# One fused transformer block: scores and row maxima one group ahead, the causal mask partly in the packed products, values of attention 2 in twos

## The chip, the cores and the metric

One core of a Trainium2 chip. The metric is the device time of one execution in microseconds, the median of several runs. The profile is of one further execution.

## What is computed

Eight sequences of 128 tokens with 128 features go through four layers, with two residual additions (fp32):

```python
x = x + attn1(cond(x))          # attn1: 16 heads of 64, no mask; cond: 3 shared + 2 of 4 picked expert MLPs, mixed by a gate
x = x + ffn(cond2(x))           # cond2: adapter of the sequence's language + layernorm
# ffn:  x = x + attention2(layernorm(x)); x = x + moe(layernorm(x))
# attention2: 16 heads of 8, causal:
att = einsum('bhqd,bhkd->bhqk', q, k) / sqrt(8)
att = where(tril, att, -inf); att = softmax(att)
# moe: 8 experts, the 2 best by the router's softmax, weights renormalised, gelu
```

## The kernel before, in words

All work is written out by hand for five engines, each with its own queue; semaphores tie them. A prologue computes the shared and picked experts (`up`, `down`) for half of the sequences and part of the other half, and then q, k and v of attention 1 for sequence 0 (`project(0, 0..5)`). Then come 14 steps. In step s (`at_step`) seven stages work on different sequences: `pn` = s+1 is projected for attention 1, `n1` = s gets scores and exponentials of attention 1, `c1` = s-1 its transposed probabilities, values and output projection, `a` = s-2 the adapter, the norm and q, k, v of attention 2, `n2` = s-4 scores and exponentials of attention 2, `c2` = s-5 its values, `r` = s-6 the second norm and the router. The mixture of experts is spread over steps 7 to 13. `up` and `down` of the last sequences lie in the slots 0 to 6.

A step has four slots g = 0..3, one for each group of four heads, and an end. TensorE's order in a slot is: `transpose_probs(0, c1, g)`, `score1(n1, g)`, the adapter's transpose (g = 0), `project(pn, g)`, `values1(c1, 0)` and `(c1, 1)` (g = 2), `up` and `down`, `transpose_probs(1, c2, g)`, `score2(n2, g)`, the adapter's products, `values2(c2, g - 1)`, and a part of the mixture of experts. At the end: `values1(c1, 2)`, `(c1, 3)`, `values2(c2, 3)`, `project(pn, 4)`, the transpose of y, `output1(c1)` (the product with `wo`, line 670), `project2(a)`, `project(pn, 5)`, `output2`.

For one group of attention 1: `score1` (line 628) writes four heads' scores into the one tile `pair`; VectorE's `rowmax` takes the negative maxima (line 1130; line 1134 for attention 2); ScalarE's `exponentials` (line 938) makes four exponentials, each with its row sum, after which `pair` is free and the next `score1` may start (`free_scores`); VectorE's `inverse` (line 1139) takes reciprocals, GpSimd's `normalise` (line 429) scales; in the next step TensorE transposes (line 646), ScalarE copies the result (`evac_probs`, line 948) and TensorE multiplies with v (`values1`, line 661; `values2`, line 726). ScalarE also copies q (line 954) and v (`evac_v`, line 961) of the projection out of the one bank `b_proj`, VectorE copies k (line 1146); `project(pn, 0)` of the next step waits for the second `evac_v`.

Attention 2 needs q and k more exact than bf16: each is split into three bf16 pieces, and all nine pairs of pieces are stacked on 9 x 8 = 72 partitions of `packed`, by DMAs through DRAM (`pack`, lines 367 to 377, SP queue). `score2` first writes the causal mask with one bf16 matmul, identity times `causal` of 512 columns (line 711), and adds four products over 72 rows (line 714). Up to group 15 all its scores go to one bank, from group 16 (`both_from`) to two in turn. `values2` reads `probT[1]`, of which there are two tiles.

## Time and profile before

| | us |
|---|---|
| median of 3 runs | 353.82 (352.95 to 355.62) |
| the profiled execution, its own time | 352.2 |
| its span, first to last instruction | 350.3 |
| TensorE busy | 321.9 (92%) |
| VectorE busy | 192.2 (55%) |
| ScalarE busy | 192.6 (55%) |
| GpSimd busy | 124.6 (36%) |

The granted TensorE clock is 0.999 of full speed over the span. PE is TensorE, PEld its weight loads, DVE VectorE, ACT ScalarE, POOL GpSimd, SPq the queue of DMAs on SyncE. The profile lists an fp32 matmul as two records. A row of the timeline merges neighbouring instructions of one kind: start, duration, engine, line, operation, and in brackets the idle time before it with what ended it. The chain of waits follows the work that ended last back through the engines; its durations are the shares of that chain, without the overlap of one matmul with the next.

### The profile page before, as it was taken

The page shows a single profiled execution, that of the slowest core. Times are in us where ns is not written, and L with a number is a line of the kernel's source. Part 1 is how long each engine was busy: PE and PEld are TensorE (multiplying, and loading weights), DVE is VectorE, ACT ScalarE, POOL GpSimd, SP SyncE. Part 2 cuts the span into 40 slices and gives each one's busy share as a digit, 9 for nine tenths or more (in the row PEclk, how much of TensorE's full clock was granted, in tenths as well). Part 3 has the DMA queues.
Part 4 walks back from the last instruction along what each step waited for, and adds up shares of the span by engine and source line. Part 5 has one row for each costly group of instructions (what it writes and reads, how often), then busy time and mean ns, then how long its engine had stood idle before and what let it go on. Part 6 is the DMA issues. An engine that isn't in the chain of part 4 may idle for free.

```text
span 350.3 us, 7516 instructions
## 1 busy us (share of the span) xinstructions
PE 321.9 (92%) x2508; PEld 246.5 (70%) x2524; DVE 192.2 (55%) x590; ACT 192.6 (55%) x689; POOL 124.6 (36%) x174
## 2 busy tenths in 40 slices
PE   8999999999999789998999999879998799989896
PEld 6457856665797667776776777558687686768786
DVE  1811234523234685758458476586774886654563
ACT  2222123253653646558597586795857769874132
POOL 2100200011222144436645546567444574243130
PEclk9999999999999999999999999999999999999999
DMA  4996560520006011413051140220502223000000
GB/s 128 310 344 212 171 195 1 153 68 0 2 0 241 0 27 49 86 56 78 19 115 26 49 73 23 78 54 30 96 0 75 42 60 72 0 18 0 2 18 15
DMA packets 47658, 26.14 MB, mean 75 GB/s; under 512 B 22788, under 2 KB 44164, under 8 KB 47492
## 3 DMA queue, kind: packets, MB, share of 16 engines
q1 hardware_dynamic: 47188, 25.58, 26.6%
q8 instruction: 21, 0.34, 0.4%
q14 instruction: 17, 0.14, 0.1%
q10 hardware_dynamic: 432, 0.08, 0.1%
HBM read 21.97 MB, written 3.67 MB: 73 GB/s over the span
## 4 chain that ended last, share of the span: by engine, by line
PE 65%; DVE 14%; ACT 9%; issue 6%; DMA 2%; POOL 2%; SPq 1%; DVEq 0%; ACTq 0%
PE bank L610 6%; PE bank L546 6%; PE bank L791 5%; PE bank L646 5%; PE bank L670 5%; PE pair L628 4%; PE bank L560 4%; PE bank L522 4%; PE bank L613 4%; PE pair L771 3%; PE bank L526 3%; PE bank L771 3%; PE bank L661 2%; ACT prob L938 2%; ACT sw L938 2%
## 5 line engine op out<-in xcount | busy, mean ns | idle before, releaser
L429 POOL TENSOR_TENSOR prob<-prob,rinv 128x512 f32<-128x512 f32 x32 | 33.3, 1042 | 90.7 <-DVE rinv L1139 90.6
L938 ACT ACTIVATE prob<-pair,negmax 128x128 f32<-128x128 f32 x128 | 45.1, 365 | 20.0 <-DVE negmax L1130 20.0
L948 ACT ACTIVATE probT<-bank 128x512 f32<-128x512 f32 x60 | 35.9, 598 | 5.3 <-PE bank L646 5.1
L791 PE MATMUL bank<-hid_all,xTw 128*128 128x128 f32 x256 | 34.9, 281 | 0.0
L1130 DVE TENSOR_REDUCE negmax<-pair 128x4 f32<-128x512 f32 x32 | 22.1, 689 | 23.0 <-PE pair L628 22.9
L791 PEld LDWEIGHTS bank<-hid_all,xTw 128*128 128x128 f32 x256 | 31.7, 191 | 3.3 <-issue 2.7
L1216 DVE SCALAR_TENSOR_TENSOR sT<-bank,wtok,sT 128x128 f32<-128x128 f32 x64 | 19.5, 344 | 12.8 <-PE bank L791 12.3
L628 PE MATMUL pair<-k,q 64*128 64x128 f32 x256 | 22.9, 297 | 3.4 <-ACT prob L938 3.3
L938 ACT ACTIVATION_READ_ACCUMULATOR prob<-pair,negmax 128x1 f32 x128 | 26.0, 203 | 0.0
L967 ACT ACTIVATE xTw<-pair 128x512 f32<-128x512 f32 x18 | 10.8, 598 | 26.9 <-PE pair L771 24.0
L429 POOL TENSOR_TENSOR sw<-sw,rinv 128x512 f32<-128x512 f32 x16 | 16.7, 1043 | 22.3 <-DVE rinv L1139 22.1
L628 PEld LDWEIGHTS pair<-k,q 64*128 64x128 f32 x256 | 16.8, 186 | 11.0 <-ACT prob L938 5.8
L1042 DVE TENSOR_SCALAR hid_all<-bank 128x512 f32<-128x512 f32 x15 | 10.4, 691 | 25.0 <-PE bank L526 12.7
L429 POOL TENSOR_TENSOR ew<-ew,rinv 128x512 f32<-128x512 f32 x16 | 16.7, 1044 | 20.4 <-DVE rinv L1139 20.4
L961 ACT ACTIVATE v<-bank 128x512 f32<-128x512 f32 x16 | 9.6, 602 | 25.7 <-PE bank L613 25.7
L1134 DVE TENSOR_REDUCE negmax<-bank 128x4 f32<-128x512 f32 x24 | 16.5, 689 | 13.0 <-PE bank L714 13.0
L546 PE MATMUL bank<-hid_all,sw 128*128 128x512 f32 x48 | 21.6, 592 | 0.0
L434 POOL TENSOR_TENSOR rstd<-veps,minus_half 128x1 f32<-128x1 f32 x24 | 13.2, 552 | 22.4 <-DVE veps L1158 22.4
L771 PE MATMUL pair<-sT,hid_all 128*128 128x256 f32 x72 | 18.9, 390 | 0.3 <-ACT xTw L967 0.3
L646 PE MATMUL bank<-ident,prob 128*128 128x128 f32 x112 | 17.7, 281 | 1.5 <-issue 1.5
L613 PE MATMUL bank<-wv_s,cT 128*128 128x512 f32 x32 | 17.1, 615 | 1.8 <-ACT v L961 1.6
L610 PE MATMUL bank<-cT,wk_s 128*128 128x128 f32 x128 | 18.3, 286 | 0.0
(183 smaller groups left out, 732.8 us busy)
## 6 DMA issues: line engine op xcount, KB each, us to landing
ew<-in_L_cond_expert_wi SPq DMA_DIRECT2D x8, 512.0 KB, 3.8
ew<-in_L_cond_expert_wo SPq DMA_DIRECT2D x8, 512.0 KB, 5.1
k_dram<-pieces SPq DMA_DIRECT2D x24, 96.0 KB, 1.8
ew<-q_dram SPq DMA_DIRECT2D x24, 96.0 KB
ew<-k_dram SPq DMA_DIRECT2D x24, 96.0 KB
hid_all<-in_L_ffn_w SPq DMA_DIRECT2D x1, 1024.0 KB, 4.8
sw<-in_L_cond_share_wi SPq DMA_DIRECT2D x3, 256.0 KB, 4.6
sw<-in_L_cond_share_wo SPq DMA_DIRECT2D x3, 256.0 KB, 5.4
```

The source lines that it names most:

```text
L429: g.tensor_tensor(part, part, rinv[t][b % 2][:, heads].unsqueeze(2).broadcast_to([P, HG, P]), ALU.mult).then_inc(norm_done[t], 1)
L546: last = mm(shared_bank(si)[:, :], swo[:, i, c, :], hid[n % 8][:, :], start=(c == 0), stop=(c == FC - 1))
L610: last = mm(b_proj[:, c * P:(c + 1) * P], w[:, ch * P:(ch + 1) * P], cT[:, b, :], start=True, stop=True)
L613: last = mm(b_proj[:, :], cT[:, b, :], wv_s[:, half * 512:(half + 1) * 512], start=True, stop=True)
L628: last = mm(pair[:, odd, c * P:(c + 1) * P], q1[b % 2][rows, ch, :], k1[b % 2][rows, ch, :], start=True, stop=True)
L646: last = nc.tensor.transpose(probT_bank(t, m)[:, h * P:(h + 1) * P], prob[t][b % 2][:, g * HG + h, :], ident[:, :])
L771: last = mm(hidden_moe(n)[:, c * GM * P:(c + 1) * GM * P], mw1[:, (e * MC + c) * P:(e * MC + c + 1) * P], zT[:, g * GM:(g + 1) * GM, :], s ...
L791: last = mm(moe_bank(k)[:, bb * P:(bb + 1) * P], hM[k % 4][:, (c * GM + bb) * P:(c * GM + bb + 1) * P], mw2[:, e * MC + c, :], start=(c == ...
L938: last = a_(prob[t][b % 2][:, head, :], shown, ACT.Exp, bias=negmax[t][b % 2][:, head:head + 1], accum_out=rowsum[t][b % 2][:, head:head + 1])
L948: a_(probT[t][m % held][:, :, :], probT_bank(t, m)[:, :], ACT.Copy).then_inc(pT_done[t], 1)
L1130: v.tensor_reduce(largest.rearrange("p (c o) -> p o c", o=2), half_score.rearrange("p o (c k) -> p o c k", c=2), AX.X, ALU.max, negate=Tru ...
L1216: last = v.scalar_tensor_tensor(acc[:, b, :], moe_bank(k)[:, bb * P:(bb + 1) * P], wtok[:, b, e:e + 1], acc[:, b, :], op0=ALU.mult, op1=AL ...
```

## The change

- Scores and row maxima run one group ahead: `ahead(step, t, g)` names the group after (n, g), which for g = 3 is group 0 of the next sequence. TensorE issues `score1(*ahead)` in each slot behind the projection and the values, and `score2(*ahead)` as the last but one of the slot; `score1(0, 0)` is in the prologue. On VectorE `rowmax` of that group follows, and `inverse` of group g is in slot g in place of slot g + 1. On ScalarE `exponentials` of g = 1 to 3 come first in the slot (those of attention 1 ahead of `evac_probs(0)`, those of attention 2 ahead of `evac_probs(1)`), and those of group 0 of the next sequence at the end of the step before, attention 1's and attention 2's both between the two `evac_v`.
- The mask: the packed products get 56 more rows (NM = 128 - 72), filled once by four DMAs from a small tile `edge`. In row r the q side is NEG where the query is below 72 + r, the k side is 1 at key 72 + r alone, so the products of 128 rows carry the mask of keys 72 to 127. The mask matmul covers the first 72 keys of each head (288 columns) and comes last.
- `values2` runs two groups at a time: (0, 1) in slot 3, (2, 3) at the end, with four `probT[1]` tiles. `both_from` moves from 16 to 18.

```diff
--- before.py
+++ after.py
@@ -44,6 +44,7 @@
     GB = 4
     GM = 2
     NP = 3
+    NM = P - NP * NP * (D // H)
 
     with ExitStack() as ctx:
         def sb(name, shape, dt=F32):
@@ -92,7 +93,8 @@
         ident = sb("ident", [P, P])
         ident_bf = sb("ident_bf", [P, P], BF16)
         ones = sb("ones", [P, P])
-        causal = sb("causal", [P, HG, P], BF16)
+        causal = sb("causal", [P, HG, P - NM], BF16)
+        edge = sb("edge", [NM, 2, P], BF16)
         minus_half = sb("minus_half", [P, 1])
         euler = sb("euler", [P, 1])
         rank = sb("rank", [P, B, NE])
@@ -129,7 +131,7 @@
         negmax = [[sb(f"negmax{t}_{i}", [P, H]) for i in range(2)] for t in range(2)]
         rowsum = [[sb(f"rowsum{t}_{i}", [P, H]) for i in range(2)] for t in range(2)]
         rinv = [[sb(f"rinv{t}_{i}", [P, H]) for i in range(2)] for t in range(2)]
-        probT = [[sb(f"probT{t}_{i}", [P, HG, P]) for i in range(4 - 2 * t)] for t in range(2)]
+        probT = [[sb(f"probT{t}_{i}", [P, HG, P]) for i in range(4)] for t in range(2)]
         oT1 = sb("oT1", [P, NCH, P])
 
         x2T = sb("x2T", [P, P])
@@ -147,7 +149,7 @@
 
         residue = sb("residue", [P, 2, P])
         pieces = [sb(f"pieces{i}", [P, 3 * NP - 1, P], BF16) for i in range(2)]
-        packed = [ew[i][0:NP * NP * DH2, :].bitcast(BF16).rearrange("p (c h t) -> p c h t", c=2, h=H) for i in range(2)]
+        packed = [ew[i][:, :].bitcast(BF16).rearrange("p (c h t) -> p c h t", c=2, h=H) for i in range(2)]
         q2p, k2p = [p[:, 0] for p in packed], [p[:, 1] for p in packed]
         q2_dram = [nc.dram_tensor(f"q2_dram{b}", [P, NP, P], BF16).ap() for b in range(B)]
         k2_dram = [nc.dram_tensor(f"k2_dram{b}", [NP, P, NP, P], BF16).ap() for b in range(B)]
@@ -193,6 +195,7 @@
         f1_mm, x2T_done, hA_done, x2b_done = sem("f1_mm"), sem("x2T_done"), sem("hA_done"), sem("x2b_done")
         var_done, rstd_done, y_done, yT_done = sem("var_done"), sem("rstd_done"), sem("y_done"), sem("yT_done")
         u_done, qk_done, v_done, split_done = sem("u_done"), sem("qk_done"), sem("v_done"), sem("split_done")
+        ld_edge = sem("ld_edge")
         ca_done, pack_out = sem("ca_done"), sem("pack_out")
         ld_pack = [sem(f"ld_pack{i}") for i in range(2)]
         oT2_done, out2_psum, u2_done, varz_done, rstdz_done = (sem("oT2_done"), sem("out2_psum"), sem("u2_done"),
@@ -267,7 +270,13 @@
 
         combine_in_slot = {2 * NG: 4, 2 * NG + 1: 5, 3 * NG: 6, 4 * NG: 7}
 
-        both_from = GB * NG
+        both_from = GB * NG + 2
+
+
+        def ahead(step, t, g):
+            b, g = divmod(NG * (step - 4 * t) + g + 1, NG)
+            return (b, g) if 0 <= b < B else None
+
         lag = 4
 
 
@@ -361,6 +370,10 @@
             sp.dma_start(mw1[:, :], moe_w1).then_inc(ld_moe, 16)
             sp.dma_start(mw2[:, :, :], moe_w2.rearrange("(c p) d -> p c d", p=P)).then_inc(ld_moe, 16)
 
+            for i in range(2):
+                for c in range(2):
+                    sp.dma_start(packed[i][0:NM, c], edge[:, c:c + 1, :].broadcast_to([NM, H, P])).then_inc(ld_edge, 16)
+
             def pack(a):
                 src, rows = pieces[a % 2], NP * DH2
                 sp.wait_ge(split_done, 2 * (a + 1))
@@ -371,7 +384,7 @@
                 if a >= 2:
                     sp.wait_ge(scores[1], NG * (a - 1))
                 for turn in range(NP):
-                    part = slice(turn * rows, (turn + 1) * rows)
+                    part = slice(NM + turn * rows, NM + (turn + 1) * rows)
                     sp.dma_start(q2p[a % 2][part, :, :],
                                  q2_dram[a].rearrange("(h d) i t -> (d i) h t", d=DH2)).then_inc(ld_pack[a % 2], 16)
                     sp.dma_start(k2p[a % 2][part, :, :],
@@ -409,7 +422,12 @@
             g.memset(euler[:, :], math.e).then_inc(const_done, 1)
             link(g.memset(causal[:, :, :], 0.0))
             g.affine_select(out=causal[:, :, :], in_=causal[:, :, :], compare_op=ALU.is_ge, fill=NEG, base=0,
-                            pattern=[[0, HG], [-1, P]], channel_multiplier=1).then_inc(const_done, 1)
+                            pattern=[[0, HG], [-1, P - NM]], channel_multiplier=1).then_inc(const_done, 1)
+            link(g.memset(edge[:, :, :], 0.0))
+            link(g.affine_select(out=edge[:, 0, :], in_=edge[:, 0, :], compare_op=ALU.is_ge, fill=NEG, base=NM - P,
+                                 pattern=[[1, P]], channel_multiplier=-1))
+            g.affine_select(out=edge[:, 1, :], in_=edge[:, 1, :], compare_op=ALU.not_equal, fill=1.0, base=NM - P,
+                            pattern=[[1, P]], channel_multiplier=-1).then_inc(const_done, 1)
             for e in range(NE):
                 g.memset(rank[:, :, e:e + 1], float(NE - e)).then_inc(const_done, 1)
             pool.wait_ge(xTw_done, 4)
@@ -707,13 +725,14 @@
                 else:
                     pe.wait_ge(exp_done[1], m - 1)
                 into = score2_bank(m)
+                pe.wait_ge(ld_edge, 64)
                 pe.wait_ge(ld_pack[b % 2], 96 * (b // 2 + 1))
-                mm(into[:, :], ident_bf[:, :], causal[:, :, :], start=True, stop=False)
                 for j in range(HG):
                     head = NG * j + g
-                    last = mm(into[:, j * P:(j + 1) * P], q2p[b % 2][:, head, :], k2p[b % 2][:, head, :],
-                              start=False, stop=(j == HG - 1))
-                last.then_inc(scores[1], 1)
+                    mm(into[:, j * P:(j + 1) * P], q2p[b % 2][:, head, :], k2p[b % 2][:, head, :],
+                       start=(j == 0), stop=False)
+                mm(into[:, :].rearrange("p (h k) -> p h k", h=HG)[:, :, 0:P - NM], ident_bf[:, :], causal[:, :, :],
+                   start=False, stop=True).then_inc(scores[1], 1)
 
             def values2(b, g):
                 m = b * NG + g
@@ -724,7 +743,7 @@
                 for j in range(HG):
                     cols = slice(32 * j, 32 * (j + 1))
                     last = mm(b_out2[cols, 0:P], v2[b % 4][:, g * P + 32 * j:g * P + 32 * (j + 1)],
-                              probT[1][m % 2][:, j, :], start=(g == 0), stop=(g == NG - 1))
+                              probT[1][m % 4][:, j, :], start=(g == 0), stop=(g == NG - 1))
                 last.then_inc(pv_done[1], 1)
 
             def output2(b):
@@ -799,6 +818,7 @@
                     up(up_in_projection[j])
                 if j in down_in_projection:
                     down(down_in_projection[j])
+            score1(0, 0)
             def moe(step, place):
                 for n in chunks_at.get((step, place), ()):
                     moe_in(n)
@@ -813,8 +833,6 @@
                     slot = NG * step + g
                     if c1 is not None:
                         transpose_probs(0, c1, g)
-                    if n1 is not None:
-                        score1(n1, g)
                     if a is not None and g == 0:
                         adapter_transpose(a)
                     if pn is not None:
@@ -822,6 +840,8 @@
                     if c1 is not None and g == 2:
                         values1(c1, 0)
                         values1(c1, 1)
+                    if ahead(step, 0, g):
+                        score1(*ahead(step, 0, g))
                     if slot in up_in_slot:
                         up(up_in_slot[slot])
                     if slot in down_in_slot:
@@ -830,20 +850,22 @@
                         gate_out(1)
                     if c2 is not None:
                         transpose_probs(1, c2, g)
-                    if n2 is not None:
-                        score2(n2, g)
                     if a is not None and g == 0:
                         adapter_in(a)
                     if a is not None and g == 1:
                         adapter_out(a)
-                    if c2 is not None and g:
-                        values2(c2, g - 1)
+                    if c2 is not None and g == 3:
+                        values2(c2, 0)
+                        values2(c2, 1)
+                    if ahead(step, 1, g):
+                        score2(*ahead(step, 1, g))
                     moe(step, g)
                 if c1 is not None:
                     values1(c1, 2)
                     values1(c1, 3)
                 if c2 is not None:
-                    values2(c2, NG - 1)
+                    values2(c2, 2)
+                    values2(c2, 3)
                 if pn is not None:
                     project(pn, 4)
                 if a is not None:
@@ -975,16 +997,19 @@
                     relus(up_in_projection[j])
                 if j in down_in_projection:
                     job_out(down_in_projection[j])
+            exponentials(0, 0, 0)
             for step in range(n_steps):
                 pn, n1, c1, a, n2, c2, r = at_step(step)
                 if step == 2:
                     gate_relu_of(1)
                 for g in range(NG):
                     slot = NG * step + g
+                    if n1 is not None and g:
+                        exponentials(0, n1, g)
                     if c1 is not None:
                         evac_probs(0, c1, g)
-                    if n1 is not None:
-                        exponentials(0, n1, g)
+                    if n2 is not None and g:
+                        exponentials(1, n2, g)
                     if c2 is not None:
                         evac_probs(1, c2, g)
                     if pn is not None and g < 2:
@@ -998,12 +1023,14 @@
                     if a is not None and g == 0:
                         act.wait_ge(f1_mm, 5 * a + 2)
                         a_(hA[:, :], b_adapt[0:A, 128:256], ACT.Relu, bias=ab1[a % 2][:, :]).then_inc(hA_done, 1)
-                    if n2 is not None:
-                        exponentials(1, n2, g)
                     for n in chunks_at.get((step, g), ()):
                         gelu(n)
                 if pn is not None:
                     evac_v(pn, 0)
+                    exponentials(0, pn, 0)
+                if ahead(step, 1, NG - 1):
+                    exponentials(1, *ahead(step, 1, NG - 1))
+                if pn is not None:
                     evac_v(pn, 1)
                 for place in "abcd":
                     for n in chunks_at.get((step, place), ()):
@@ -1228,6 +1255,7 @@
                     relus(up_in_projection[j])
                 if j in down_in_projection:
                     job_out(down_in_projection[j])
+            rowmax(0, 0, 0)
             for b in range(2, GB):
                 combine(b)
             for step in range(n_steps):
@@ -1236,15 +1264,15 @@
                     gate_products(1)
                 for g in range(NG):
                     slot = NG * step + g
-                    if n1 is not None:
-                        rowmax(0, n1, g)
-                        if g:
-                            inverse(0, n1, g - 1)
                     if a is not None and g == 0:
                         dve.wait_ge(f1_mm, 5 * a + 1)
                         v.tensor_copy(x2T[:, :], b_adapt[:, 0:P]).then_inc(x2T_done, 1)
                     if pn is not None and g >= 2:
                         evac_k(pn, g - 2)
+                    if ahead(step, 0, g):
+                        rowmax(0, *ahead(step, 0, g))
+                    if n1 is not None:
+                        inverse(0, n1, g)
                     if a is not None and g == 2:
                         dve.wait_ge(rstd_done, 2 * a + 1)
                         standardise(0, xn[:, :], x3[:, :])
@@ -1259,14 +1287,6 @@
                     if step == 2 and g == 0:
                         gate_max(1)
                         gate_norm(1)
-                    if n2 is not None:
-                        rowmax(1, n2, g)
-                        if g:
-                            inverse(1, n2, g - 1)
-                    if slot in combine_in_slot:
-                        combine(combine_in_slot[slot])
-                    if c1 is not None and g == 2:
-                        evac_o(c1, 0)
                     if a is not None and g == 1:
                         dve.wait_ge(f1_mm, 5 * a + 3)
                         dve.wait_ge(x2b_done, a + 1)
@@ -1277,6 +1297,14 @@
                         standardise(1, yn[:, :], u_all[:, a, :])
                         dve.wait_ge(ld_ffn, 80)
                         v.tensor_tensor(y_s[:, :], yn[:, :], ln1_bc[:, :], ALU.mult).then_inc(y_done, 1)
+                    if ahead(step, 1, g):
+                        rowmax(1, *ahead(step, 1, g))
+                    if n2 is not None:
+                        inverse(1, n2, g)
+                    if slot in combine_in_slot:
+                        combine(combine_in_slot[slot])
+                    if c1 is not None and g == 2:
+                        evac_o(c1, 0)
                     if r is not None and g == 1:
                         dve.wait_ge(rstdz_done, r + 1)
                         standardise(2, zn[:, :], u2[:, :])
@@ -1284,12 +1312,8 @@
                     if g == 0 and step in weights_at:
                         router_weights(weights_at[step])
                     moe_adds(step, g)
-                if n1 is not None:
-                    inverse(0, n1, NG - 1)
                 if c1 is not None:
                     evac_o(c1, 1)
-                if n2 is not None:
-                    inverse(1, n2, NG - 1)
                 if c2 is not None:
                     dve.wait_ge(pv_done[1], NG * (c2 + 1))
                     v.tensor_copy(oT2[:, :], b_out2[:, 0:P]).then_inc(oT2_done, 1)
```

## Rows read from the trace of the kernel before

**Rows 1.** The page's first part: busy us (share), instructions, each engine.
```profile
PE 321.9 (92%) x2508; PEld 246.5 (70%) x2524; DVE 192.2 (55%) x590; ACT 192.6 (55%) x689; POOL 124.6 (36%) x174
```

**Rows 2.** By step: stretch, length, busy PE, PEld, DVE, ACT, POOL.
```profile
113.30:133.50 20.20, 17.05 (x147) 13.33 (x148) 14.46 (x43) 10.14 (x42) 5.42 (x7) 1.00 0.05 13
133.50:151.40 17.90, 16.90 (x145) 13.11 (x144) 11.74 (x33) 10.47 (x41) 8.18 (x13) 1.00 0.29 70
151.40:172.20 20.80, 18.89 (x163) 14.37 (x164) 14.41 (x41) 15.50 (x73) 12.20 (x17) 1.00 0.26 60
172.20:195.70 23.50, 22.33 (x213) 17.12 (x214) 13.67 (x38) 17.75 (x77) 12.36 (x17) 1.00 0.24 54
195.70:219.70 24.00, 22.70 (x215) 17.29 (x216) 15.34 (x45) 18.18 (x78) 13.27 (x20) 1.00 0.23 52
219.70:244.50 24.80, 21.00 (x198) 16.17 (x201) 17.27 (x55) 18.95 (x78) 16.05 (x25) 1.00 0.21 51
...
266.00:285.00 19.00, 15.92 (x135) 12.71 (x136) 14.14 (x49) 13.13 (x43) 10.08 (x17) 1.00 0.23 58
```

**Rows 3.** The list of waits: engine, line, waited for; us in total, times, longest.
```profile
ACT prob L938 <- DVE negmax L1130: 20.0, 20, 2.0
...
PE pair L628 <- ACT prob L938: 3.3, 6, 2.0
...
PE bank L711 <- ACT sw L938: 2.1, 2, 1.3
```

**Rows 4.** The chain of waits in step 6: start, us, what.
```profile
196.35 0.65 PE pair L628 x8
...
197.25 0.89 PE bank L610 x8
198.14 0.44 PE bank L646 x4
...
201.13 1.09 PE bank L610 x8
...
203.03 0.22 PE bank L711
203.24 0.23 PE bank L714 x4
...
203.88 0.36 PE bank L726 x8
...
206.61 1.02 PE bank L661 x16
```

**Rows 5.** The timeline of step 0.
```profile
71.97 0.69 DVE L1130 TENSOR_REDUCE negmax<-pair 128x4 f32<-128x512 f32 x1 [3.42 <-PE pair L628]
...
72.70 0.37 ACT L938 ACTIVATE prob<-pair,negmax 128x128 f32<-128x128 f32 x1 [0.78 <-DVE negmax L1130]
...
74.09 0.61 ACT L954 ACTIVATE q<-bank 128x512 f32<-128x512 f32 x1
...
74.91 0.72 PE L628 MATMUL pair<-k,q 64*128 64x128 f32 x8
...
82.48 3.60 PE L546 MATMUL bank<-hid_all,sw 128*128 128x512 f32 x8
```

**Rows 6.** Timeline of VectorE: a combine (step 2), the normalisation's ends (step 3).
```profile
118.39 1.12 DVE L1093 SCALAR_TENSOR_TENSOR cT<-sT,gl,cT 128x128 f32<-128x128 f32 x3
...
142.61 0.34 DVE L1161 TENSOR_SCALAR eT<-eT,mv,rstd 128x128 f32<-128x128 f32 x1
...
144.26 0.69 DVE L1153 COPY oT<-bank 128x512 f32<-128x512 f32 x1
```

**Rows 7.** Timeline: last packing DMA; by stretch: also DMA share, GB/s.
```profile
141.75 0.43 SPq L377 DMA_DIRECT2D ew<-k_dram  x1
...
142.00:144.00 2.00, 2.00 (x28) 1.66 (x28) 1.86 (x6) 1.54 (x9) 0.82 (x1) 1.00 0.93 162
```

## The prediction

> **What bounds the kernel now.** First the engine table: TensorE is busy for 321.9 of 350.3 us, which leaves 28.4 us for all its idle time, while VectorE and ScalarE are busy for 55% each [rows 1]. Then a table by step, cut at each step's first transpose [rows 2]. Busy against length it shows TensorE idle for 3.1 us in step 2, 1.0 in step 3, 1.9 in step 4, 1.2 and 1.3 in steps 5 and 6, 3.8 in step 7 (12.3 in these six) and 3.1 in step 9. In steps 5 to 7 ScalarE is busy for 17.8 to 19.0 of about 24 us, so it is second. Then the list of waits [rows 3]: TensorE's score1 waits 3.3 us for ScalarE's exponentials of the group before (one `pair` tile holds the scores), score2's mask matmul 2.1 us for those of attention 2; ScalarE in turn waits 20.0 us for row maxima. So TensorE bounds the kernel, and what the change can win is a part of those idle times, and matmul time.
>
> **The durations** are from the chain of waits in step 6 [rows 4] and the timeline of step 0 [rows 5]. TensorE: S1 (one score1) 0.65; P (one `project`) 0.89, but 1.09 right behind S1; transposes T 0.44, in tiled surroundings some 0.6; V1 pair 1.02, V2 0.36; mask 0.22 and the four score2 products 0.23. From the end of an S1 to the first moment at which the next may start: the row maximum starts at 71.97, the exponentials at 72.70, the next ScalarE instruction at 74.09, and the result is seen some 0.2 later [rows 5]. That is 2.4 us behind the end of S1, and with S1's own 0.65 a cycle of 3.1. For ScalarE four exponentials take 1.39, a copy is started each 0.5 and seen 0.64 behind its start.
>
> **Matmul time.** The mask matmul falls from 512 columns to 288. 0.22 x 224/512 = 0.096 us, 32 times: 3.1 us. The four products read 128 rows in place of 72, with as many columns. I take them as unchanged: four of them take 0.23, 0.06 for each 128 columns of bf16, and the mask's 512 columns over 128 rows take 0.22, the same rate [rows 4]. Bounds of the mask's gain: nothing (the 0.22 is all start-up) and the whole 0.22 a group, 7.0 us. A page rates this lower: the Trainium skill, "TensorE: Matmul & The Clock Gate", section "Back-to-back issue gap", puts a sustained 512-column matmul at about 131 ns, and an estimate by it is 0.131 x 224/512 x 32 = 1.8 us. The 0.22 of this trace does not agree with that figure. Values2 in twos saves at most one return from tiled to full matmuls in a step; at 0.20 (the 1.09 against 0.89) steps 5 to 12 give 0 to 1.6 us, and what I take of it is in the walks below.
>
> **Order: a walk step by step.** I lay each engine's queue out in the new order, with the durations above, and compare with the step now. A slot is one g. Between one S1 and the next stands the same work as before, only cut at another place, so where a slot is short the cycle of 3.1 us still sets its length. The new order helps where ScalarE had stood idle for a maximum. It hurts where the long work of a slot is now queued behind the S1 and not ahead of it.
> Steps 0 and 1: S1(0,0) is where it was. Now only P stands between it and S1(0,1), which cannot start before 74.3; it started at 74.91 behind a down projection [rows 5], which now follows it: 1.3 later for what comes then, of which the following slots give back 0.6 (a wait of `up` for a relu). In slot 3, S1(1,0) needs the exponentials of (0,3). On ScalarE these are behind the copy of the shared expert's output, and that waits for the down projection of 3.60 us [rows 5]. The projection ends at about 87.7, the copy and exponentials at 89.8, while P is done at 88.6: 1.2 us lost. At the step's end ScalarE's second copy of v is behind 1.39 of exponentials, and the next P waits for it, 0.5. The walk reaches step 2 at 2.4 us later than now, 0.65 of it the S1 moved forward out of step 2.
> Step 2: its idle time comes largely from VectorE, whose row maximum of slot 1 is queued behind a combine (1.12 for three of its four operations [rows 6]). In the new order the maximum of slot 1 still follows the first combine and that of slot 2 the second, and the copy of k is in between: stalls of 1.25 and 1.35 in the walk. Net -0.3.
> Step 3: 0.95 ahead of S1 in slot 3 (only T and P stand before it), 0.4 for a score2 moved in; won are 0.5 of the stalls in slots 0 and 1, and 0.7 at the end, where VectorE copies oT earlier: +0.1.
> Step 4, from its first T: S1(1) done 2.25, score2(1) 3.05; S1(2) waits until 4.65, score2(2) until 6.5; P 8.3, V1 9.3, S1(3) 9.95, score2(3) 10.65; P 12.0, S1 13.0. Then score2(next, 0) waits for the exponentials of attention 2's group 3. Their maximum is behind VectorE's normalisation in slot 2 (142.61 to 144.26, 1.65 us, in step 3 [rows 6]): attention 1's maximum 10.7, normalisation 12.5, maximum 13.3, exponentials 14.9. That is 1.9 us lost at one place, and values1 and P4 stand behind it on TensorE. `wo` starts at 17.8, now 17.4. Net +0.4.
> Steps 5 and 6: S1(1) done 2.1, T 2.7, score2(1) 3.5, P 4.8; S1(2) waits until 5.6, since ScalarE starts these exponentials only at 4.0, behind three copies and hA; T 6.9, score2(2) 7.9, P 9.4, V1 10.4, S1(3) 11.0, score2(3) 12.05; T 13.0, P 13.9, S1 14.6, T 15.2, V2 twice 15.8, score2 from 16.05 (maximum 14.4, exponentials 16.05), V1 17.4, V2 18.05, P4 19.1, `wo` 19.2. It now starts at 19.9 from the first T. -0.6 each.
> Step 7 (no projection): ScalarE's two groups of exponentials and two copies, 3.7 us a slot, against some 3 of TensorE; but an S1 and, net, no score2 have left the step. `wo` at 15.9, now 17.4: -1.5.
> Step 8: the transpose of slot 2 no longer waits behind exponentials, 0.5, mask 0.4: -0.9. Step 9: the reciprocals come a slot earlier, so GpSimd is free earlier for the power that y needs: -0.7. Steps 10 and 11: -0.5, a part of the mask. Step 12 and the end: 0.
> Sum: +2.4 -0.3 +0.1 +0.4 -0.6 -0.6 -1.5 -0.9 -0.7 -0.5 = -2.2 us.
>
> **Edits at nothing.** Three more set-up instructions on GpSimd lie under its idle time early on: TensorE asks for this mask only at about 145 us. The four DMAs of `edge` are 4 x 56 x 16 packets of 256 B, 0.92 MB. The packing's like packets move at 162 GB/s [rows 7], so 5.7 us, behind the weights of the experts loaded at 106 us and done some 20 us before the first pack; in between SP waits for work. Without this cover they would cost up to 5.7. Score2(0,0) is asked for a slot earlier: the last packing DMA is issued at 141.75 and the DMA engines are 0.93 busy until 144 [rows 7], about 10.8 us behind the step's start at 133.5; the walk asks at 11.9. So 1 us of cover; if it lands 2 us later than that, the price is 1.
>
> **Rivals.**
> A, the queues come free: the new distance between scores and exponentials takes out 8 of the 12.3 us idle in steps 2 to 7, the mask gives its 3.1, and the start costs 2: -9.1, so 344.7. For it: ScalarE's 20.0 us of waiting for maxima. Against: by the walk the exponentials' cycle and VectorE's order put new stalls at the same places.
> B, new waits win: score2(next, 0) waits for the last exponentials of its step in steps 5, 6 and 7 as in step 4. The price is up to 1.9 in each, 5.7 on top of -2.2: +3.5, so 357.3, slower than before. It decides where VectorE reaches that maximum later than 14.4 in the step; each us behind this is one lost.
> C, the mask doesn't get cheaper: 3.1 less won, +0.9, so 354.7. For it: no row shows a bf16 matmul of a width between 128 and 512 columns.
> D, V1 is now directly followed by S1, column tiles and then row tiles. The trace has V2 and V1, two widths of column tiles, side by side at no price that shows, but not this pair. At the 0.20 of a return to full matmuls it costs 1.4 in steps 1 to 7: -0.8, so 353.0. The Trainium skill, "TensorEngine Tiling (Array Packing)", section "Key Properties", says that a change of tiling mode drains TensorE, which would be such a price. By that rule, the 1.09 against 0.89 behind S1 [rows 4] agrees.
>
> **How the numbers follow.** The profiled execution took 352.2 us, its span 350.3; the median of the runs is 353.8, 1.6 above it. -2.2 gives a span of 348.1, 350.0 in that execution's terms, and 351.6 in terms of the median. Chances: forecast 0.45, A 0.25, B 0.1, C 0.1, D 0.1. The forecast's own range is 348.5 to 354, an error of half a us in each of some six steps. With the nearer half of A, C, D and the nearer part of B the range is 346 to 356. 1% (350.3 to 357.4) is about what a measurement of this kernel can tell from no change. Faster by over 1%: A and a third of the forecast, 0.4. Slower: most of B, 0.08. The rest, 0.52, is within.
>
> **What would show it.** The mask near 0.12 in the chain (C: 0.22). In step 0 two waits of TensorE for ScalarE's exponentials of about 1 us. In step 4 a wait of score2 for exponentials of about 1.9 in slot 3 (A: none; B: also in steps 5 to 7). Steps 5 and 6 shorter by 0.6. ScalarE's wait for maxima falls in all cases; if it falls and the time does not, idle time was only moved. The forecast is wrong if steps 2 to 7 together shrink by over 5 us.

## The result and the profile after

The changed kernel takes 356.93 us (355.06 to 358.52, 15 runs) against 353.48 (15 runs) of the kernel before: ratio 1.010, interval 1.0081 to 1.0118. It is slower by 3.5 us. Forecast were 351.6 and a range up to 356. Its profiled execution took 357.31 us, 5.1 more than that of before; that pair shows 1.7 more than the medians do. Their mean granted clocks differ, 0.999 before and 0.990 after. Of 102 further executions of the kernel before only 10 ran at 1.00, 39 at about 0.995 and 50 at about 0.99, so the profile of before is one of its rare undisturbed executions. Executions of like clock are compared under "The half clock by itself": there the changed kernel is slower by 2.8 to 2.9 us.

The page's first part, the changed kernel (against [rows 1]):

```profile
span 355.4 us, 7539 instructions
...
PE 318.0 (89%) x2524; PEld 249.0 (70%) x2524; DVE 197.2 (55%) x590; ACT 193.1 (54%) x689; POOL 124.6 (35%) x177
```

TensorE has 3.9 us less to do and needs 5.1 longer: its idle time rose from 28.4 to 37.4 us. The table by step, cut at each step's first transpose of after (columns as in [rows 2]; steps 2 to 7 and, last, step 9):

```profile
116.47:136.61 20.14, 17.00 (x148) 13.41 (x148) 14.59 (x43) 10.13 (x42) 5.39 (x7) 1.00 0.34 53
136.61:156.29 19.68, 16.86 (x151) 13.38 (x149) 12.94 (x34) 11.89 (x49) 8.10 (x13) 1.00 0.28 63
156.29:178.82 22.53, 19.26 (x166) 15.26 (x165) 15.41 (x41) 15.91 (x73) 12.11 (x17) 0.92 0.23 56
178.82:201.87 23.05, 21.92 (x215) 17.01 (x214) 13.59 (x38) 17.78 (x80) 12.36 (x17) 1.00 0.26 55
201.87:225.83 23.96, 22.22 (x217) 17.12 (x216) 16.93 (x47) 18.32 (x78) 13.64 (x20) 1.00 0.24 52
225.83:250.71 24.88, 20.65 (x191) 16.54 (x192) 17.40 (x53) 17.38 (x69) 15.39 (x24) 0.93 0.23 51
272.70:290.31 17.61, 15.32 (x136) 12.38 (x135) 14.21 (x49) 13.11 (x43) 10.14 (x17) 1.00 0.27 63
```

Length against [rows 2] gives what each step cost, beside the forecast's own walk:

| step | forecast | measured |
|---|---|---|
| 0 and 1 (with the 0.3 before) | +2.4 | +3.2 |
| 2 | -0.3 | -0.1 |
| 3 | +0.1 | **+1.8** |
| 4 | +0.4 | **+1.7** |
| 5 and 6, each | -0.6 | -0.5 |
| 7 | -1.5 | **+0.1 to +0.6** |
| 8 | -0.9 | **+0.5** |
| 9 | -0.7 | -1.4 |
| 10 and 11 | -0.5 | **+0.7** |
| 12 and the end | 0 | -0.9 |

(A wait of 0.5 stands at the border of steps 6 and 7. By the lengths they cost 0.0 and +0.1; counted to step 7, it makes them -0.5 and +0.6.) Two steps stand out by their last column but two, the granted clock: 0.92 and 0.93. A finer table, of step 4 and step 7:

```profile
171.00:172.00 1.00, 0.62 (x5) 0.33 (x5) 0.97 (x5) 0.32 (x2) 1.00 (x2) 0.77 0.14 39
172.00:173.00 1.00, 1.00 (x11) 0.97 (x12) 1.00 (x2) 0.00 (x0) 0.85 (x1) 0.50 0.18 41
173.00:174.00 1.00, 1.00 (x11) 0.67 (x7) 0.69 (x2) 0.00 (x0) 0.23 (x1) 0.50 0.31 90
...
240.00:243.00 3.00, 2.85 (x25) 2.19 (x29) 1.56 (x4) 1.82 (x10) 2.67 (x3) 0.50 0.21 59
```

TensorE's timeline says what it did before:

```profile
171.38 0.48 PE L732 MATMUL bank<-ew 128*128 128x128 bf16 x4 [1.59 <-ACT ew L960]
...
172.03 1.98 PE L679 MATMUL bank<-probT,v 128*64 128x128 f32 x16
173.94 1.62 PE L631 MATMUL bank<-wv_s,cT 128*128 128x512 f32 x2
...
240.15 0.61 PE L732 MATMUL bank<-ew 128*128 128x128 bf16 x4 [2.55 <-ACT sw L960]
...
240.93 1.98 PE L679 MATMUL bank<-probT,v 128*64 128x128 f32 x16
```

In slot 3 the scores of the next sequence's group 0 (L732) wait 1.59 us in step 4 and 2.55 us in step 7 for the last exponentials. The walk had put this wait at 1.9 in step 4 and had it nowhere else. Behind them TensorE works at 1.2 GHz (the granted clock of 0.50 above) in this execution: V1 takes 1.98 in place of 1.09, the projection 1.62 in place of 1.12. The list of waits against [rows 3]:

```profile
ACT prob L960 <- DVE negmax L1157: 11.0, 10, 2.4
...
PE pair L646 <- ACT prob L960: 7.9, 12, 1.2
```

ScalarE's wait for maxima fell from 20.0 to 11.0, and TensorE's for exponentials rose from 3.3 to 7.9: idle time was moved.

### The profile page after: what moved, and what is told of

Same layout as the page of the kernel before. It is cut to its first block, busy times and chain, and to the rows that moved or that the text cites. A ratio compares the mean times of both kernels' runs of the same rounds, so it can differ in the third digit from the quotient of the medians.

```text
span 355.4 us, 7539 instructions
## 1 busy us (share of the span) xinstructions
PE 318.0 (89%) x2524; PEld 249.0 (70%) x2524; DVE 197.2 (55%) x590; ACT 193.1 (54%) x689; POOL 124.6 (35%) x177
## 4 chain that ended last, share of the span: by engine, by line
PE 64%; DVE 14%; ACT 12%; issue 7%; POOL 2%; DVEq 0%; ACTq 0%; POOLq 0%
PE bank L564 6%; PE bank L810 5%; PE bank L628 5%; PE pair L646 4%; PE bank L540 4%; PE bank L578 4%; PE bank L688 4%; PE bank L664 4%; PE bank L631 4%; ACT prob L960 4%; PE bank L679 3%; PE bank L544 3%; PE pair L790 3%; PE bank L790 3%; ACT sw L960 2%
## 5 line engine op out<-in xcount | busy, mean ns | idle before, releaser
L810 PE MATMUL bank<-hid_all,xTw 128*128 128x128 f32 x256 | 33.8, 277 | 0.8 <-DVE sT L1243 0.8
L1161 DVE TENSOR_REDUCE negmax<-bank 128x4 f32<-128x512 f32 x25 | 17.1, 683 | 4.8 <-PE bank L734 4.7
L960 ACT ACTIVATE ew<-bank,negmax 128x128 f32<-128x128 f32 x52 | 18.4, 375 | 2.3 <-DVE negmax L1161 2.3
L679 PE MATMUL bank<-probT,v 128*64 128x128 f32 x256 | 19.3, 297 | 0.1
```

Of the source, the lines that this page charges most:

```text
L679: last = mm(b_out1[odd * DH1:(odd + 1) * DH1, (ch % 4) * P:(ch % 4 + 1) * P], v1[b % 2][:, head * DH1:(head + 1) * DH1], probT[0][m % 4][: ...
L810: last = mm(moe_bank(k)[:, bb * P:(bb + 1) * P], hM[k % 4][:, (c * GM + bb) * P:(c * GM + bb + 1) * P], mw2[:, e * MC + c, :], start=(c == ...
L960: last = a_(prob[t][b % 2][:, head, :], shown, ACT.Exp, bias=negmax[t][b % 2][:, head:head + 1], accum_out=rowsum[t][b % 2][:, head:head + 1])
```

## The experiments

Times are medians; the ratio with its interval is to runs of the kernel before on the same chip (their medians lie between 353.15 and 354.02). The table gives the start of output1 in steps 1 to 8, by the timeline of each profile, less that of before (109.72, 130.15, 148.04, 168.81, 192.14, 215.78, 237.56, 259.76); a step's cost is the difference of two neighbours.

| kernel | 1 | 2 | 3 | 4 | 5 | 6 | 7 | 8 |
|---|---|---|---|---|---|---|---|---|
| changed | 3.23 | 3.07 | 4.86 | 6.69 | 6.19 | 5.73 | 6.23 | 6.69 |
| changed, again (e9) | 3.14 | 2.99 | 4.78 | 5.52 | 5.10 | 4.63 | 5.20 | 5.62 |
| e10, waits filled | 3.02 | 2.88 | 4.67 | 5.41 | 4.99 | 4.52 | 3.82 | 4.28 |
| e3, S1 later | 1.81 | 1.66 | 3.44 | 4.18 | 3.76 | 3.29 | 3.50 | 4.96 |
| e4, score2 at end | 2.95 | 2.79 | 3.97 | 4.11 | 3.53 | 2.56 | 1.52 | 2.27 |
| e14, reciprocals | 3.10 | 2.24 | 3.35 | 3.56 | 3.06 | 2.60 | 2.81 | 4.26 |
| e7, only attention 2 leads | 0.15 | 0.50 | 1.03 | 8.46 | 12.86 | 16.78 | 21.81 | 22.51 |
| e12, only attention 1 leads | 3.00 | 2.86 | 4.05 | 12.06 | 18.20 | 22.95 | 27.91 | 28.15 |
| e1, mask alone | -0.11 | 0.34 | 0.34 | 0.25 | 0.14 | -0.05 | -0.25 | -0.43 |
| e17, three moves | 1.83 | 0.95 | 1.42 | 0.85 | 0.27 | -0.70 | -2.38 | -1.58 |
| e18, mask and reciprocals | -0.10 | -0.11 | -0.11 | -0.84 | -1.11 | -1.54 | -2.25 | -2.52 |

### The parts alone

**e1** is the kernel before with only the mask part: the 56 extra rows, the four DMAs, and

```diff
-                mm(into[:, :], ident_bf[:, :], causal[:, :, :], start=True, stop=False)
...
+                mm(into...[:, :, 0:P - NM], ident_bf[:, :], causal[:, :, :], start=False, stop=True)
```

> The kernel before with the mask's part of the change alone: 56 rows of mask in the packed products, a mask matmul of 288 columns behind them, the four DMAs of edge. Theory (the order of the queues made the change slow, the mask is a gain): the mask's share of the chain falls from 0.22 to 0.12 us, 32 times, of which steps 4 to 7 keep most and steps 8 to 11, where TensorE waits anyway, little: 351 to 352.5 us. Rival (the mask's part costs, by its DMAs, its 128 rows or a later packing): 354 us or more.

352.65, ratio 0.9973 (0.9954 to 0.9991); repeated in a later group (e16) 352.72, 0.9967 (0.9947 to 0.9986). The mask gains, but about 1 us of the 3.1. In the chain the mask takes 0.12 in place of 0.22, as forecast, here in the changed kernel:

```profile
163.62 0.12 PE bank L734
```

So the matmul is cheaper by all that was said. That the rest of the 3.1 falls into slots that end in a wait is likely, but no run separates it.

**e2** is the kernel before with only the values in twos:

```diff
-                    if c2 is not None and g:
-                        values2(c2, g - 1)
+                    if c2 is not None and g == 3:
+                        values2(c2, 0)
+                        values2(c2, 1)
```

> The kernel before with the values of attention 2 in twos alone (groups 0 and 1 in slot 3, 2 and 3 at the end, four probT tiles). Theory (this part is near nothing: one return to full matmuls less in a step, 0.15 to 0.2 us in eight steps, part of it in front of waits): 352.5 to 353.5 us. Rival (it makes TensorE wait at the step's end, where the copy of the last group is now needed for two products): 354.5 us or more.

353.25, ratio 1.0003 (0.9979 to 1.0027): nothing in the median. This hides two effects: six of its twelve executions ran at a mean clock of 0.986 or less, as 3 of 102 of the kernel before did, and at like clock (table further below) it is 0.7 to 1.2 us faster. Neither part costs time by its median, so the loss is the lead's: 1.010 less what the mask gives, some 4.5 us.

**e7 and e12** take one of the two leads away. e7 puts attention 1 back, e12 attention 2, each on all engines; e7's edit on TensorE:

```diff
+                    if n1 is not None:
+                        score1(n1, g)
...
-                    if ahead(step, 0, g):
-                        score1(*ahead(step, 0, g))
```

> The changed kernel with attention 1 put back to the old order on all three engines (scores, maxima, exponentials, reciprocals); attention 2 still leads by one group, mask and values in twos as changed. Theory: the 3.0 us lost in steps 0 and 1 and much of step 3 belong to attention 1's lead and go away, the loss in slot 3 of step 4 or 7 stays: 353 to 354.5. Rival: attention 1's lead is what gained in steps 5, 6 and 9, and without it these steps lose what the start wins: 355.5 to 357.

> The changed kernel with attention 2 put back to the old order on all engines (scores, maxima, exponentials, reciprocals, two score banks from group 16); attention 1 still leads, mask and values in twos as changed. Theory: the long waits of slot 3 in steps 4 and 7 and their half clock belong to attention 2's lead and are gone, the start's 3 us stay: 353 to 354.5, with step 4 at most 0.5 and step 7 at most 0 longer than before. Rival: the two leads need each other as the run with attention 2 alone in the lead showed, and attention 1 alone in the lead leaves attention 2's scores waiting for exponentials in each slot: 357 or more.

e7 373.01, ratio 1.0565 (1.0523 to 1.0606); e12 381.88, ratio 1.0807 (1.0771 to 1.0842). Both theories fell; e12's rival was right in kind and far too small in size. Half of the change costs 20 to 28 us where the whole costs 3.5, and nearly all of it from step 4 on, where both attentions run. A part is clock: the mean granted clock is 0.963 to 0.972 in e7 and 0.941 to 0.959 in e12. The chain of waits of e12 in step 5:

```profile
195.77 1.41 ACT prob L960 x8
...
197.22 0.74 PE pair L646 x8
...
197.98 0.69 DVE negmax L1155
...
200.29 0.69 DVE negmax L1159
...
202.51 1.41 ACT prob L960 x8
203.92 0.04 issue
203.96 0.71 PE pair L646 x8
```

Here one S1 to the next takes 6.74 us, the slots before it 5.4 and 5.5; in step 5 of the kernel before it was 4.1 to 4.7. ScalarE's queue holds attention 2's exponentials of this slot (they wait for the maximum L1159, which stands behind the normalisation) and only then attention 1's of the next, which free `pair`. In e7, by the order of the queue, it is the other way round: attention 2's exponentials stand behind attention 1's, which wait for a maximum made in this slot, and L732 waits 19.2 us in all. So a lead of one attention alone holds the other up: what shares a queue has to be ready at the same distance.

**e8** is e7 with the scores of the next sequence's group 0 at the end of the step (the edit of e4, below).

> As the run before (only attention 2 leads), and its scores of the next sequence's group 0, with their maximum, moved from slot 3 to the end of the step, behind values and project 4. Theory: this takes out both losses, the start's and that of the long wait: 351 to 352.5, faster than the kernel before. Rival: the gains of the two edits overlap or the lead of attention 2 gains nothing by itself: 352.5 to 354, no better than the mask alone (352.65).

371.02, ratio 1.0485 (1.0444 to 1.0527). Both expectations fell with e7's.

### The start, and slot 3

**e3** puts S1 behind the long projections in slots 0 to 6, and on VectorE the maximum and the reciprocals of attention 1 likewise:

```diff
-                    if ahead(step, 0, g):
-                        score1(*ahead(step, 0, g))
                     if slot in up_in_slot:
                         up(up_in_slot[slot])
                     if slot in down_in_slot:
                         down(down_in_slot[slot])
+                    if ahead(step, 0, g):
+                        score1(*ahead(step, 0, g))
```

> The changed kernel, with score1 of the next group behind the up and down projections of slots 0 to 6 in place of ahead of them, and VectorE's row maximum moved with it. Theory (the loss of 3.0 us in step 0 comes from the long work now being queued behind a score1 that waits for exponentials): the two waits of 1.07 and 1.19 us in step 0 vanish, step 0 is 2 to 3 us shorter, total 354 to 355 us. Rival (the time comes back in the steps behind it, since the cycle of scores, maximum and exponentials is as long as before): 356.5 to 357.

355.44, ratio 1.0055 (1.0034 to 1.0075). It gains 1.4 us at the start, all of it there (table), less than expected. The two waits that the walk had named for step 0, of the changed kernel:

```profile
74.53 0.72 PE L646 MATMUL pair<-k,q 64*128 64x128 f32 x8 [1.07 <-ACT prob L960]
...
90.15 0.71 PE L646 MATMUL pair<-k,q 64*128 64x128 f32 x8 [1.19 <-ACT prob L960]
```

**e4** moves the scores of the next sequence's group 0 from slot 3 to the end of the step, behind values and `project 4`, and their maximum likewise.

```diff
-                    if ahead(step, 1, g):
+                    if g < 3 and ahead(step, 1, g):
                         score2(*ahead(step, 1, g))
...
+                if ahead(step, 1, 3):
+                    score2(*ahead(step, 1, 3))
```

> The changed kernel, with score2 of the next sequence's group 0 moved from slot 3 to the step's end, behind the values and project(pn, 4), and its row maximum behind the copies of oT and yT. Theory (TensorE's waits of 1.59 us in step 4 and 2.55 in step 7 stand in front of work that was ready, and the clock falls to half in both): no wait of over 1 us there, no stretch at half clock, steps 4 and 7 shorter by about 1.6 + 1.5 and 2.5 + 1.5, less what the values wait for themselves: 351 to 353 us. Rival 1 (the clock falls for another reason): the half clock stays, 354 to 355. Rival 2 (the exponentials it feeds come too late for the next step): a new wait in slot 0 of each step, 356 or more.

354.44, ratio 1.0022 (1.0005 to 1.004), between the theory and the first rival. By the table step 4 costs 0.1 in place of 1.8 and step 7 gains 1.0 in place of losing 0.5, though the clock of this execution is at half from about 229 to 232 us. Step 3 gives 0.6: there L732 had waited 0.64 for the packing.

**e6** asks why the last exponentials of attention 2 are late: their maximum, and the reciprocals with it, go ahead of the normalisation in slot 2.

```diff
+                    if g == 2 and ahead(step, 1, g):
+                        rowmax(1, *ahead(step, 1, g))
+                    if g == 2 and n2 is not None:
+                        inverse(1, n2, g)
                     if a is not None and g == 2:
                         dve.wait_ge(rstd_done, 2 * a + 1)
```

> The changed kernel with one move on VectorE: in slot 2 the maximum and the reciprocals of attention 2 stand ahead of the normalisation of x3 (1.65 us) and not behind it. Theory: the last exponentials of attention 2 are late because their maximum is queued behind the normalisation. Then the two long waits of TensorE in slot 3 of steps 4 and 7 shrink by about 1.6 each, the clock doesn't fall, and the time is 351.5 to 354. Rival: the maximum itself waits for the scores, VectorE stands still in front of the normalisation, and the transpose of y and output1 come later by the same amount: 355.5 to 357.5.

358.39, ratio 1.0139 (1.0105 to 1.0173), worse than both expectations. Its profile is of its slowest execution, 360.82. There the two long waits only shrink to 1.17 and 2.13 us, and output1 waits longer for the copy of oT (before this move 0.9 in two waits), as the rival had it:

```profile
PE bank L688 <- DVE oT L1180: 4.4, 6, 1.0
```

Two instructions were moved at once, so how much is due to the maximum and how much to the reciprocals is open.

**e11** has the edits of e3 and e4 together.

> The changed kernel with both moves at once: attention 1's scores behind the long up and down projections of slots 0 to 6, and attention 2's scores of the next sequence's group 0 at the end of the step. Each alone took 1.6 and 2.0 us off. Theory: the two losses lie in different steps and add: 352.5 to 353.8, level with the kernel before and no better than the mask alone (352.65). Rival: the first one's gain at the start was given back later by what the second one mends (or the other way about): 351 to 352.3 if it mends more, 354.5 or more if they overlap.

354.33, ratio 1.0025 (1.0004 to 1.0046): no more than e4 alone, by the medians. At like clock they add: at 1.00 e11 takes 353.2 where e4 takes 354.3 and the one such execution of the changed kernel 355.1; the medians hide it, since e11 ran at 1.00 in 3 of 12 executions and e4 in 7. Its profile (clock 1.00) has both gains: output1 starts 1.7 us late in step 1 and 0.4 in step 8.

### The half clock by itself

**e5** and **e10** keep the changed kernel as it is and fill the two waits with matmuls of no use; e5 has 9 and 12 of them, e10 6 and 10:

```diff
+                    if g == 3:
+                        for _ in range({4: 6, 7: 10}.get(step, 0)):
+                            mm(b_out2[:, 400:500], ident[:, :], ident[:, 0:100], start=True, stop=True)
```

> The changed kernel, with TensorE kept busy by small matmuls of no use (100 columns of fp32, into unused columns of a bank, 9 of them in slot 3 of step 4 and 12 in slot 3 of step 7) while it would else wait 1.59 and 2.55 us for attention 2's last exponentials. The wait itself stays. Theory: the larger part of what steps 4 and 7 lost beyond the forecast (1.4 and 2.1 us) is not the wait but TensorE at half its clock behind it: the granted clock stays near 1 in both stretches and the time falls by about 3, to 353.5 (352.9 to 354.5). Rival: the wait alone is the loss and the half clock hits work that is hidden: no change, 356 to 357.5.

> The changed kernel itself, unedited, as the neighbour of the next run on the same chip, so that the half clock can be priced without a shift between chips. Expected 356.5 to 357.3, with the granted clock down to half behind the waits of 1.59 and 2.55 us in slot 3 of steps 4 and 7.

> The changed kernel with TensorE kept busy in the two long waits, as in the fill of the second group of runs, but with matmuls that fit into them (6 in place of 9 in step 4, 10 in place of 12 in step 7; there one took 0.25 us with its two records, and in step 4 they ran 0.6 us past the moment at which the wait had ended). Theory: each half clock costs some 1.1 to 1.5 us and the excess of the fill 0.5, so this is 2.5 to 3 us below the unedited changed kernel: 353.7 to 354.7. Rival: the half clock costs nothing that can be measured: within 0.7 of the unedited kernel.

e5 355.47, ratio 1.0086 (1.0058 to 1.0114), misses its 353.5; e9, the changed kernel unedited, 356.38, ratio 1.0087 (1.0065 to 1.0109); e10 355.21, ratio 1.0054 (1.0035 to 1.0073). Adding useless work takes 1.2 us off, half of what was expected, with intervals that overlap by a little. e10's step 7:

```profile
235.65 2.37 PE L859 MATMUL bank<-ident 128*128 128x100 f32 x20
...
238.95 0.40 PE L732 MATMUL bank<-ew 128*128 128x128 bf16 x4 [0.35 <-ACT sw L963]
...
239.40 1.09 PE L679 MATMUL bank<-probT,v 128*64 128x128 f32 x16
```

V1 is back at 1.09, and step 7 gains 0.7 where it lost 0.6 in e9: 1.3 us for this half clock. In step 4 e9, the same kernel with the same wait, did not fall at all:

```profile
171.30 0.40 PE L732 MATMUL bank<-ew 128*128 128x128 bf16 x4 [1.59 <-ACT ew L960]
...
171.75 1.09 PE L679 MATMUL bank<-probT,v 128*64 128x128 f32 x16
```

Step 4 costs 0.7 in that execution and 1.8 in the other: 1.1 us for the half clock. The long wait of step 7 does not always bring it either. e13 (below) is the changed kernel up to step 8, unfilled:

```profile
239.09 0.40 PE L732 MATMUL bank<-ew 128*128 128x128 bf16 x4 [2.56 <-ACT sw L960]
...
239.54 1.09 PE L679 MATMUL bank<-probT,v 128*64 128x128 f32 x16
```

Its clock stays at 1.00, and its step 7 gains the same 0.7 as the filled one. So the filling buys the clock and nothing else.

The kernel before has such a wait too, 2.04 us in step 2, which its own profile shows without any fall. In the profiles of e1, e16 and e2, which have the same wait, the clock falls behind it; e1:

```profile
121.59 0.72 PE L640 MATMUL pair<-k,q 64*128 64x128 f32 x8 [2.03 <-ACT prob L951]
122.23 1.97 PE L622 MATMUL bank<-cT,wk_s 128*128 128x128 f32 x8
```

So kernels are compared best at like clock. The table gives the mean time in us of the executions whose mean granted clock was nearest to each value, with their number (e13 to e18 are described below):

| kernel | clock 1.00 | 0.995 | 0.99 |
|---|---|---|---|
| before | 352.3 (10) | 353.2 (39) | 354.1 (50) |
| changed, with e9 | 355.1 (1) | 356.0 (7) | 357.0 (11) |
| e10, waits filled | 355.2 (6) | 356.1 (1) | |
| e5, filled longer | 355.3 (6) | 357.1 (1) | 358.0 (3) |
| mask alone, e1 and e16 | 351.2 (1) | 351.8 (10) | 352.8 (10) |
| e2, values in twos | 351.6 (2) | 352.0 (1) | 353.0 (3) |
| e4, score2 at end | 354.3 (7) | 355.3 (4) | |
| e11, both moves | 353.2 (3) | 354.5 (8) | 356.7 (1) |
| e13, copy first | 355.7 (1) | 356.7 (1) | 358.0 (3) |
| e14, reciprocals | 353.1 (1) | 354.0 (5) | 355.7 (5) |
| e17, three moves | 351.1 (5) | 352.0 (1) | |
| e18, mask and reciprocals | 348.9 (1) | 350.0 (3) | 351.6 (2) |

A fall of the mean clock by 0.005 goes with 0.9 to 1.0 us in the kernel before and in the changed one. The filling lets six executions of seven run at 1.00, where one of 21 did without it, and at 1.00 the filled kernel is no faster than the unfilled one. That is why 1.2 us came and not 2.5: not every unfilled execution has both half clocks. The change's loss at like clock is 2.8 to 2.9 us; the clock adds the rest of the 3.5.

### VectorE beside GpSimd

**e14.** What is left is step 3. VectorE and GpSimd at its end, the changed kernel:

```profile
150.19 0.32 DVE L1188 TENSOR_SCALAR eT<-sT,mv,rstd 128x128 f32<-128x128 f32 x1
150.35 1.05 POOL L447 TENSOR_TENSOR prob<-prob,rinv 128x512 f32<-128x512 f32 x1 [0.33 <-DVE rinv L1166]
150.54 1.01 DVE L1299 TENSOR_TENSOR eT<-eT,ln_bc 128x128 f32<-128x128 f32 x1
...
151.48 0.68 DVE L1161 TENSOR_REDUCE negmax<-bank 128x4 f32<-128x512 f32 x1
...
152.08 0.67 DVE L1180 COPY oT<-bank 128x512 f32<-128x512 f32 x1
...
152.90 2.02 PE L688 MATMUL bank<-wo_s,oT 128*128 128x128 f32 x16 [0.59 <-DVE oT L1180]
```

Before, this multiplication took 0.29 in steps 2 and 3. Here the reciprocals just ahead of it set GpSimd's normalisation going, and the multiplication ends 0.15 us behind it. e14 moves attention 1's reciprocals of group 3 behind it:

```diff
-                    if n1 is not None:
+                    if n1 is not None and (a is None or g < 3):
                         inverse(0, n1, g)
...
                         v.tensor_tensor(y_s[:, :], yn[:, :], ln1_bc[:, :], ALU.mult).then_inc(y_done, 1)
+                    if n1 is not None and a is not None and g == 3:
+                        inverse(0, n1, g)
```

> The changed kernel with attention 1's reciprocals of group 3 moved behind the multiplication that makes y on VectorE (slot 3 of steps 2 to 7), so that GpSimd's normalisation doesn't run beside it in step 3. Theory: in step 3 the multiplication takes 0.29 in place of 1.01 us, the copy of oT and with it output1 come 0.7 earlier, and step 3 costs 0.6 to 0.8 less; elsewhere it may gain as much again or nothing. Time 355.3 to 356.4. Rival: the slow multiplication is covered, output1 waits for the values and their copy: step 3 as before within 0.2, time 356.2 to 357.

354.61, ratio 1.0033 (1.0008 to 1.0058): about 2 us below the changed kernel (1.3 to 2.0 at like clock), more than expected, by the move of one instruction of 0.17. The same place:

```profile
149.64 0.29 DVE L1299 TENSOR_TENSOR eT<-eT,ln_bc 128x128 f32<-128x128 f32 x1
149.85 0.17 DVE L1166 RECIPROCAL rinv<-rowsum 128x4 f32<-128x4 f32 x1
149.94 0.66 DVE L1161 TENSOR_REDUCE negmax<-bank 128x4 f32<-128x512 f32 x1
150.10 1.04 POOL L447 TENSOR_TENSOR prob<-prob,rinv 128x512 f32<-128x512 f32 x1 [0.92 <-DVE rinv L1166]
...
150.52 0.68 DVE L1180 COPY oT<-bank 128x512 f32<-128x512 f32 x1
```

By the table (against e9, whose clock is the same there) steps 2 and 3 get 0.7 shorter each and step 4 0.5. Note the maximum (L1161): it too runs beside GpSimd and takes its 0.66. It reads one tile, in a bank of PSUM; the multiplication reads two tiles of SBUF. The Trainium skill, "SBUF — State Buffer", section "Who interferes with whom", says that a VectorE instruction with two SBUF inputs contends with a GpSimd instruction that reads SBUF, and that the order of issue decides which of the two is blocked. By that rule, the trace agrees: 1.01 beside GpSimd, 0.29 without.

Two inputs are not the only such case here. In the kernel before an instruction that reads one large tile of SBUF, and else takes 0.32 to 0.34, ended just behind GpSimd's as well:

```profile
145.71 1.04 POOL L429 TENSOR_TENSOR prob<-prob,rinv 128x512 f32<-128x512 f32 x1 [0.74 <-DVE rinv L1139]
...
146.12 0.71 DVE L1161 TENSOR_SCALAR eT<-sT,mv,rstd 128x128 f32<-128x128 f32 x1
```

### Steps 8 to 11

**e13** puts the copy of the transposed probabilities ahead of the exponentials again, from step 8 on, since TensorE's transposes wait 1.22, 1.06 and 1.22 us for it in steps 10 and 11, where before one transpose waited 0.43 in each:

```diff
-                    if n2 is not None and g:
+                    if n2 is not None and g and step < 8:
                         exponentials(1, n2, g)
                     if c2 is not None:
                         evac_probs(1, c2, g)
+                    if n2 is not None and g and step >= 8:
+                        exponentials(1, n2, g)
```

> The changed kernel with one move on ScalarE, from step 8 on: the copy of attention 2's transposed probabilities stands ahead of the exponentials of attention 2 again and not behind them. Theory: the transposes of attention 2 wait for that copy 1.2, 1.2, 1.1 and 1.2 us in steps 9 to 11 (and 0.4 in step 8) because 1.4 us of exponentials stand ahead of it; these waits go, and steps 10 and 11 cost at least 1 us less: 353.5 to 355.2 against 356.4 to 356.9 of the changed kernel. Rival: the exponentials then end later and the wait returns at the scores of the next group or at GpSimd: 356 or more.

357.77, ratio 1.012 (1.0091 to 1.0149): not faster, and at like clock 0.6 to 1.0 slower than the changed kernel. The waits went and came back at the scores, as the rival said; one of three (1.31, 1.83, 1.83):

```profile
294.81 0.40 PE L732 MATMUL bank<-ew 128*128 128x128 bf16 x4 [1.83 <-ACT ew L960]
```

Either the transposes or the scores are behind 1.4 us of exponentials. **e15**, this on top of e11, took 355.43, ratio 1.0045 (1.002 to 1.007), again no gain.

> The changed kernel with three moves at once: attention 1's scores behind the long projections of slots 0 to 6, attention 2's scores of the next sequence's group 0 at the end of the step (these two together measured 354.33), and from step 8 on the copy ahead of the exponentials. Theory: the third adds its 2 us in other steps than the first two: 351.5 to 353, faster than the kernel before by 0.3 to 0.6%. Rival: with the first two the waits in steps 9 to 11 are not on the path: 353.8 or more.

### Two kernels faster than before

**e17** is e11 and e14 together. **e18** is the kernel before with the mask part (e1) and, in slot 3, the reciprocals of group 2 of both attentions behind the multiplication for y.

> The changed kernel with three moves: attention 1's scores behind the long projections of slots 0 to 6, attention 2's scores of the next sequence's group 0 at the end of the step, and attention 1's reciprocals of group 3 behind the multiplication for y. The first two together measured 354.33, the third alone took some 2 us off. Theory: they add: 352 to 353, and with the mask's gain taken out of it the lead as such gains nothing. Rival: the third's gain is hidden once the first two are in: 353.8 to 354.8.

> The kernel before with the mask part, and in slot 3 the reciprocals of group 2 of both attentions moved behind the multiplication for y on VectorE, so that GpSimd's normalisations don't run beside it in steps 4 to 7 (there it took 1.01 in place of 0.29 us). The mask alone: ratio 0.997. Theory: the transpose of y and output1 wait for VectorE in the kernel before as well, so each of four steps gets 0.3 to 0.7 shorter: ratio 0.989 to 0.994, faster than both kernels. Rival: GpSimd's later normalisations hold up VectorE's next instructions or the transposes, or the wait of output1 is for the values: ratio 0.995 to 1.0.

e17 351.13, ratio 0.9926 (0.9902 to 0.995), better than expected; e18 350.23, ratio 0.9907 (0.9876 to 0.9937). Without any lead e18 is no slower than the mended lead. At like clock it is 2.0 to 2.2 us faster (few executions), and e17 is only level with the mask alone, 351.1 against 351.2. What e17 has over the mask alone in the medians is the clock: it ran at 1.00 in five executions of six, the mask alone in one of 24. So its theory that the lead as such gains nothing holds at like clock, and even that needs the third move. Its multiplication in step 4, 1.01 us long in the kernel before:

```profile
166.72 0.29 DVE L1292 TENSOR_TENSOR eT<-eT,ln_bc 128x128 f32<-128x128 f32 x1
166.93 0.30 DVE L1152 RECIPROCAL rinv<-rowsum 128x4 f32<-128x4 f32 x3
167.15 0.67 DVE L1166 COPY oT<-bank 128x512 f32<-128x512 f32 x1
...
167.97 1.80 PE L682 MATMUL bank<-wo_s,oT 128*128 128x128 f32 x14
```

## Why the prediction was wrong

The sum said -2.2 against the profiled execution, and +5.1 came there, 3.5 by the medians. Some 2.4 of the 5.1 is the half clock of steps 4 and 7, for which the profile of before has no counterpart; of the other executions of before, nine in ten ran below a mean clock of 1.00. In the order of the sum's steps:

- **Steps 0 and 1** (+2.4; +3.2): right in mechanism. Both waits of step 0 stand where the walk had them, 1.07 for 1.3 and 1.19 for 1.2.
- **Step 2** (-0.3; -0.1): the number is right by luck. The multiplication for y now runs beside GpSimd here too, 1.01 in place of 0.29, and e14, which takes that away, makes the step 0.7 shorter. The order alone gained some 0.8.
- **Steps 5 and 6** (-0.6 each; -0.5 each): right.
- **Step 3** (+0.1; +1.8): the failed step is "and 0.7 at the end, where VectorE copies oT earlier". It doesn't, the copy starts 1.75 us later in the step (152.08 - 136.61 against 147.22 - 133.50): the walk laid each engine's queue out with fixed durations, and moving `inverse` had been booked as a change of place only. It starts GpSimd beside the multiplication, 0.7 us. e14 shows this. A further 0.6 is the packing: score2(0,0) waited 0.64 for DMAs, for which the text had seen "1 us of cover" (its 10.8 us into the step is 10.5 by its own rows). It took the packing's place in the step from the kernel before, but the last DMA is now issued 9.8 us into the step and not 8.3; e4, which asks later, gives 0.6 back.
- **Step 4** (+0.4; +1.8, and +0.7 in e9): the wait was forecast (1.9; 1.59), its consequence not. No term stood for TensorE's clock behind it: 1.1 us where it falls.
- **Step 7** (-1.5; +0.5 to +0.6): two errors. The slot-3 wait was not forecast for this step (rival B had it; its longest, 2.55, is here), and 1.3 of half clock follow. Without the half clock, filled (e10) or not (e13), the step gains 0.7, so 0.8 of the -1.5 is still missing, and the wait is that part: e11, whose scores don't wait there and whose clock stays at 1.00, gains 1.7 in step 7.
- **Step 8 and steps 10 and 11** (-0.9 and -0.5; +0.5 and +0.7): the walk had the transposes freed from exponentials and did not see that `exponentials` now stand ahead of `evac_probs(1)`, for which the next transpose waits. e13 shows that turning the two round does not win it back. How much of the loss these waits are is argued and not shown, above all in step 8. **Step 9** gained 1.4 for 0.7.
- **The mask** (worth 3.1 by the prediction and by its rival C, in the walks by parts): the matmul got cheaper by the forecast 0.1 each, the kernel by 1 us in the medians (e1, 0.9973 and 0.9967) and 1.1 to 1.4 at like clock. Its worth was mis-sized by more than a factor of two.

Of the rivals: A had the queues come free; instead TensorE's idle time rose. B, 357.3, gave the time that came within 0.4, but by luck: its mechanism is half right, since the wait stands in step 7 with 2.55, not with 1.9 in each of 5, 6 and 7 (in step 6 the same scores wait 0.32), and the rest of its time came from the half clock, VectorE and steps 8 to 11, of which it said nothing. C is refuted by the chain's 0.12. For D nothing speaks: in step 4 an S1 right behind V1 took 0.67 in the chain, as one behind a projection did.

What stays open: how much of the start's 3.2 is the cycle from one S1 to the next (e3 took out 1.4), and what in steps 8 to 11 costs what.

## What to carry to other kernels

In this kernel the lead moved idle time from one engine to another and did not pay; of two streams that share queues, leading one alone cost 20 to 28 us. A row of small instructions must be laid out with its neighbours on the other engines: which reciprocals release GpSimd, and what VectorE multiplies meanwhile, was worth more than the whole reordering. And a wait of TensorE like those of 1.6 to 2.6 us here is to be booked with a possible 1.1 to 1.3 on top for the clock behind it, in the kernel before as well: one profile can show none of it, so executions of like clock are to be compared.

## What the runs showed of the hardware

- TensorE at 1.2 GHz behind a wait in a busy stretch, in some executions and not in others: after 2.55 us in step 7 in two of three profiles (e9 and the changed kernel; not e13), after 2.03 to 2.04 in step 2 in three of five (e1, e16, e2; not before, e18), after 1.59 in step 4 in one of five (the changed kernel; not e3, e9, e13, e14). In steps 4 and 7 it cost 1.1 and 1.3 us. With useless matmuls in the waits six executions of seven kept a mean clock of 1.00.
- A VectorE multiplication of two SBUF tiles takes 0.29 alone and 1.01 beside a GpSimd multiplication of 1.05, on and off by its place, an instruction on one such tile 0.71 in place of 0.32 to 0.34, while a maximum out of PSUM keeps its 0.66 to 0.68. In the kernel before five of the multiplication's eight instances already ran at 1.01.
- GpSimd's own row does not show this: 1.04 to 1.05 in both cases. In the places shown its instruction started first, and VectorE's, the second, paid.
